# A Mamba layer with a blockwise-FP4 feed-forward on one core: the D x term moved from TensorE products to VectorE, and two rings changed

## The chip, the cores and the metric

One core of a Trainium2 chip runs the whole kernel. The metric is the device time of one execution in microseconds (us), as a median over executions; the profile comes from one further execution. The engines are TensorE (PE; its weight loads are PEld), VectorE (DVE), ScalarE (ACT), GpSimd (POOL) and SyncE (SP), which here only issues DMAs.

## The reference, cut to what matters

x is (4, 1024, 128), float32. d_inner is 256, d_state 16, four convolution taps, one delta a token.

```python
xz = x @ in_proj_w.T + in_proj_b
x_main, z = split(xz, 2)
xc = silu(causal_depthwise_conv(x_main, conv_w) + conv_b)
ssm = xc @ x_proj_w.T + x_proj_b
B, C, delta = ssm[..., :16], ssm[..., 16:32], softplus(ssm[..., -1:])
# for each token t:
h = exp(A * delta_t) * h + delta_t * B_t * x_t      # (256, 16) a sequence
y = sum_n(h * C_t) + D * x_t
# then
y = (y * silu(z)) @ out_proj_w.T + out_proj_b
x1 = layernorm(x + layernorm(y + x) * ln_gamma + ln_beta)
out = layernorm(x1 + ffn(x1))     # ffn: silu(gate) * up, then down; inputs and weights of all
                                  # three products quantised to FP4 in blocks of 16
```

## The kernel before, in words

**Tiling.** The 4 sequences of 1024 tokens are cut into 8 halves of 512 tokens (HALF). A tile j is one state index n of one half g, with 256 channels in two blocks m of 128 partitions: j = 16 g + n, so 128 tiles. For each tile TensorE places delta B x in PSUM (place_dbx, L1076: x_tok times a diagonal selection sel_B of B delta), ScalarE makes dA = exp(A delta) (exp_dA, L594), VectorE runs the recurrence as a scan along the tokens (scan, L801), GpSimd multiplies the states by C (times_C, L440: hs times C_rep into hc), and TensorE adds the result, transposed, into y_ps (sum_states, L1098: rows are tokens).

**Steps and slots.** All engines loop over steps s = 0 to 11. A step has 32 slots u (GpSimd: 16 slots k, two u each). In step s the half g = s-1 is scanned, f = s gets its x_proj, softplus and selections, early = s+1 gets its convolution and z projection, e = s-2 goes through gate, out_proj and two layernorms, e2 = s-3 through the feed-forward, e3 = s-4 through the last layernorm. The order within each engine is written out by hand: each engine goes through its slots in order and waits on semaphores. So an instruction that waits holds up everything behind it on its engine.

**Where D x is added.** At slots 9 and 10 TensorE runs start_y(g, b) (L1083 to L1092): it waits until the gate of the half before has read y_ps (gated), and opens the accumulation of y_ps with products of xc and a diagonal matrix D_diag, 8 matmul instructions for each b. D_diag is built once in the setup (L747). sum_states of tiles 0 to 5 follow at slots 11 to 16, the later ones tile by tile, both lagging behind the scans.

**The way of y out.** ScalarE drains y_ps into y_tok in the next step (drain_y, slots 4 and 5), TensorE transposes it back into y_ps so that partitions are channels (turn_y, slot 6), VectorE multiplies it by silu(z) at slot 7 (gate, L818), and TensorE runs out_proj at slots 11 and 12 (L1125).

**C and delta.** ScalarE drains the 33 rows of x_proj (L563). SyncE stores C to DRAM and loads it spread over the partitions, in four groups of four states a half: load_C(f, q), L308, 1 MB each. C_rep holds 16 states, so a group of half f waits for the multiplies of the same group of half f-1: `hc_ready >= 16(f-1) + 4(q+1)`. hc_ready counts times_C. delta takes the same way, through spread_dt(f): a store of 2 KB (L314), a wait for it, and a load spread over the partitions (L319). GpSimd computes it in softplus(f) at k = 8. ScalarE needs dt_rep for the first tile of the next half at slot 26 (it makes dA three tiles ahead); at the same slot 26, behind it, stands silu_conv(early) (L546), and TensorE's in_proj_z(early) (L1035) at slots 27 and 29 waits for that.

**SyncE's order** in a step, one queue, each with its own wait: load_C(g, 3), store(e3), load_x_epi(e+1), store_C(f), load_C(f, 0), load_x_front(early+1), load_C(f, 1), spread_dt(f), load_C(f, 2):

```python
if early is not None and early + 1 < HALVES:
    sp.wait_ge(xT_filled, early + 1)
    load_x_front(early + 1)
if f is not None:
    load_C(f, 1)
    spread_dt(f)
    load_C(f, 2)
```

**Buffers.** xc has 2 buffers of a half, gate_z 3, C_rep one of 16 states, hs 8 tiles, hc 4, dA 5.

Of the kernel before, what the change touches and what calls it, by code (L numbers as in the profile page):

```python
# [5 lines left out]
ALU = mybir.AluOpType  # L6
ACT = mybir.ActivationFunctionType
# [4 lines left out]
P = 128  # L12
# [13 lines left out]
def mamba_fp4_ffn_kernel(  # L26
# [22 lines left out]
    N = A_log.shape[1]  # L49
# [21 lines left out]
    GROUPS = N // GROUP  # L71
    SEL_RING = 2

    x_halves = x.rearrange("b (h c p) m -> p (b h) c m", p=P, c=CH)
    out_halves = out.rearrange("b (h c p) m -> p (b h) c m", p=P, c=CH)

    with ExitStack() as ctx:
        def sb(name, shape, dt=F32):
            return ctx.enter_context(nc.sbuf_tensor(name, shape, dt))

        def sem(name):
            return ctx.enter_context(nc.semaphore(name))
# [19 lines left out]
        A_neg = sb("A_neg", [P, BLKS, N])  # L102
        D_diag = sb("D_diag", [P, BLKS, P])
        ssm_bias = sb("ssm_bias", [SSM, 1])
# [4 lines left out]
        xT = sb("xT", [P, TAPS - 1 + SEQ])  # L109
        xc = sb("xc", [P, 2, BLKS, HALF])  # L110
        gate_z = sb("gate_z", [P, 3, BLKS, HALF])
# [10 lines left out]

        sel_B = sb("sel_B", [P, SEL_RING, GROUP * CH, P])
        C_rep = sb("C_rep", [P, N, HALF])
        dA = sb("dA", [P, DA_RING, BLKS, HALF])
# [63 lines left out]
        C_stored = sem("C_stored")  # L189
        C_loaded = [sem(f"C_loaded{q}") for q in range(GROUPS)]  # L190
        stored = sem("stored")
# [72 lines left out]

        SET_COLUMNS, SET_TAPS, SET_DVE = 9, 16, 22
        FFW_LINKS = 10 * -(-(FW + FF) // (4 * P))
# [19 lines left out]
        def _(sp):  # L286
# [16 lines left out]
            def load_C(f, q):  # L303
                if q == 0:
                    sp.wait_ge(C_stored, 16 * (f + 1))
                if f > 0:
                    sp.wait_ge(hc_ready, N * (f - 1) + GROUP * (q + 1))
                sp.dma_start(C_rep[:, GROUP * q:GROUP * (q + 1), :].rearrange("p n t -> p (n t)"),  # L308
                             C_dram[f:f + 1, GROUP * q * HALF:GROUP * (q + 1) * HALF].partition_broadcast(P))\
                    .then_inc(C_loaded[q], 16)  # L310

# [66 lines left out]
        def _(pool):  # L378
# [52 lines left out]
            def times_C(j):  # L431
                g, n = j // N, j % N
                if j == 0:
                    pool.wait_ge(ffw_pe, 1)
                if n % GROUP == 0:
                    pool.wait_ge(C_loaded[n // GROUP], 16 * (g + 1))
                if j >= HC_RING:
                    pool.wait_ge(y_added, 2 * (j - HC_RING + 1))
                pool.wait_ge(scanned, 2 * j + 2)
                G.tensor_tensor(hc[:, j % HC_RING, :, :],  # L440
                                hs[:, j % H_RING, :].rearrange("p (m t) -> p m t", m=BLKS),
                                C_rep[:, n:n + 1, :].broadcast_to([P, BLKS, HALF]), ALU.mult).then_inc(hc_ready, 1)

# [80 lines left out]
        def _(act):  # L524
# [15 lines left out]
            def drain_conv(f):  # L540
                act.wait_ge(conv_filled, BLKS * f + 1)
                A.activation(xc[:, f % 2, 0, :], f_ps[:, :], ACT.Identity, bias=conv_bias[:, 0:1]).then_inc(conv_drained, 1)  # L542

            def silu_conv(f):
                act.wait_ge(conv_filled, BLKS * f + 2)
                A.activation(xc[:, f % 2, 1, :], f_ps[:, :], ACT.Silu, bias=conv_bias[:, 1:2]).then_inc(xc_ready, 1)  # L546
                act.wait_ge(conv_drained, f + 1)
                A.activation(xc[:, f % 2, 0, :], xc[:, f % 2, 0, :], ACT.Silu).then_inc(xc_ready, 1)

# [163 lines left out]
        def _(dve):  # L713
# [31 lines left out]
            dve.wait_ge(consts, 6)  # L745
            for n in range(BLKS):
                put(V.tensor_scalar(D_diag[:, n, :], ident[:, :], columns[:, 6 + n:7 + n], None, ALU.mult))  # L747
            dve.wait_ge(set_pe, 3)
# [61 lines left out]
            def linked():  # L810
                dve.wait_ge(dve_chain, links[0])

            def gate(e, m):
                if m == 0:
                    dve.wait_ge(y_turned, e + 1)
                    dve.wait_ge(z_ready, e + 1)
                z = gate_z[:, e % 3, m, :]
                V.tensor_tensor(z, y_ps[:, m, :], z, ALU.mult).then_inc(gated, 1)  # L818
# [103 lines left out]
            for s in range(STEPS):  # L922
# [3 lines left out]
                for u in range(SLOTS):  # L926
# [4 lines left out]
                    if e3 is not None and u == 4:  # L931
                        token_moments(2)
                    if e is not None and u == 7:
                        gate(e, 0)
                        gate(e, 1)
# [33 lines left out]
        def _(pe):  # L969
# [68 lines left out]
            def ssm_by_channel(f):  # L1038
                pe.wait_ge(xc_ready, BLKS * (f + 1))
                pe.wait_ge(z_drained, BLKS * (f + 1))  # L1040
                if f >= 4:
                    pe.wait_ge(out_ready, f - 3)
                for m in range(BLKS):
                    last = T.matmul(f_ps[0:SSM, :], xproj_T[:, m, :], xc[:, f % 2, m, :], start=(m == 0),  # L1044
                                    stop=(m == BLKS - 1))
                last.then_inc(rows_filled, 1)
# [8 lines left out]
            def x_by_token(f, i):  # L1055
                if i == 0:
                    pe.wait_ge(ssm_ready, f + 1)
                else:
                    pe.wait_ge(x_tok_ready, 2 * f + 1)
                for c in range(2):  # L1060
                    for m in range(BLKS):
                        last = T.transpose(f_ps[:, (c * BLKS + m) * P:(c * BLKS + m + 1) * P],
                                           xc[:, f % 2, m, (2 * i + c) * P:(2 * i + c + 1) * P], ident[:, :])
                last.then_inc(tok_filled, 1)
# [17 lines left out]

            def start_y(g, b):  # L1083

                if g > 0:
                    pe.wait_ge(gated, BLKS * (g - 1) + b + 1)
                else:
                    pe.wait_ge(ffw_ready, 4)
                for c in (2 * b, 2 * b + 1):
                    for m in range(BLKS):  # L1090
                        T.matmul(y_slice(c, m), xc[:, g % 2, m, c * P:(c + 1) * P], D_diag[:, m, :],  # L1091
                                 start=(c == 2 * b and m == 0), stop=False, skip_group_check=True)  # L1092

            def sum_states(j, b):
                pe.wait_ge(hc_ready, j + 1)
                for c in (2 * b, 2 * b + 1):
                    for m in range(BLKS):
                        last = T.matmul(y_slice(c, m), hc[:, j % HC_RING, m, c * P:(c + 1) * P], ident[:, :],  # L1098
                                        is_transpose=True, start=False, stop=(j % N == N - 1), skip_group_check=True)
                last.then_inc(y_added, 1)  # L1100
# [84 lines left out]
            for s in range(STEPS):  # L1185
# [3 lines left out]
                for u in range(SLOTS):  # L1189
# [22 lines left out]
                    if f is not None and u == 8:  # L1212
                        ssm_by_channel(f)
                    if g is not None and u in (9, 10):
                        start_y(g, u - 9)
                    if f is not None and u == 10:
# [49 lines left out]
```

## Time and profile before

| | |
|---|---|
| median of 3 runs | 697.72 us (695.73 to 698.41) |
| the profiled execution's own time | 696.87 us |
| its span in the trace | 695.1 us |
| PE busy | 612.0 us (88%) |
| PEld busy | 505.1 us (73%) |
| POOL busy | 484.8 us (70%) |
| DVE busy | 460.6 us (66%) |
| ACT busy | 390.3 us (56%) |
| share of the chain of waits: PE, POOL, DMA, issue, ACT, DVE | 55%, 16%, 11%, 6%, 6%, 5% |

How to read it: busy time counts the instructions of an engine; the span runs from the first to the last record. The chain of waits starts at the last instruction and goes back, at each step to what released it or to the instruction before it on its engine. A start time in a timeline is in us from the span's start. The granted clock of TensorE is 1.00 at 2.4 GHz and 0.50 at 1.2 GHz.

### The profile page before, as it was taken

To read this page: it belongs to the slowest core of one execution; us is meant where nothing else is said; L and a number is where in the kernel's file an instruction comes from. 1 tells how busy PE (TensorE), PEld (TensorE's weight loads), DVE (VectorE), ACT (ScalarE), POOL (GpSimd) and SP (SyncE) were. 2 spreads that over 40 slices of the span, in tenths; PEclk is the share of its full clock that TensorE was granted. 3 is DMA by queue.
4 is the path that set the end of the run, shared out by engine and by line. 5 is a ranking of instruction groups with operands and counts; after the bars stand their busy time and mean duration, and the time that the engine had idled before them with its cause. 6 is when DMAs were issued, how large, how long until landed. Compare 5 with 4: busy or idle time off the path is not lost.

```text
span 695.1 us, 10994 instructions
## 1 busy us (share of the span) xinstructions
PE 612.0 (88%) x4270; PEld 505.1 (73%) x4270; DVE 460.6 (66%) x696; ACT 390.3 (56%) x652; POOL 484.8 (70%) x356
## 2 busy tenths in 40 slices
PE   3857999999999999999999999999997899793513
PEld 2324888897879788888888887979796889682403
DVE  3703656867757975698559866895679678955431
ACT  1247856583759475848485757656673565323331
POOL 1013676978776996699769975998779888974322
PEclk9978999999999999999999999999999999998766
DMA  2008221123112221232104210321023200000000
GB/s 72 15 3 275 76 76 76 62 89 82 61 62 91 64 77 61 60 110 77 61 28 142 76 62 17 135 77 64 17 79 91 104 20 17 0 1 16 0 16 15
DMA packets 25202, 43.92 MB, mean 63 GB/s; under 512 B 6098, under 2 KB 19902, under 8 KB 21054
## 3 DMA queue, kind: packets, MB, share of 16 engines
q1 hardware_dynamic: 25150, 43.22, 18.8%
q8 instruction: 33, 0.54, 0.4%
q14 instruction: 19, 0.16, 0.1%
HBM read 40.84 MB, written 2.38 MB: 62 GB/s over the span
## 4 chain that ended last, share of the span: by engine, by line
PE 55%; POOL 16%; DMA 11%; issue 6%; ACT 6%; DVE 5%; SPq 1%; POOLq 0%; ACTq 0%; DVEq 0%
PE dbx_ps L1076 19%; PE y_ps L1098 7%; DMA dt_dram<-dt_tok 7%; POOL hc L440 7%; PE gr_ps L1144 6%; POOL ff_h L480 4%; PE f_ps L1023 3%; DMA dt_rep<-dt_dram 3%; PE f_ps L1174 3%; PE f_ps L1035 2%; PE f_ps L1044 2%; PE y_ps L1091 2%; PE gr_ps L1157 2%; DVE hs L801 1%; ACT dA L594 1%
## 5 line engine op out<-in xcount | busy, mean ns | idle before, releaser
L440 POOL TENSOR_TENSOR hc<-hs,C_rep 128x1024 f32<-128x1024 f32 x128 | 302.2, 2364 | 104.3 <-DVE hs L801 49.5
L1076 PEld LDWEIGHTS dbx_ps<-sel_B,x_tok 128*128 128x128 f32 x2048 | 254.4, 192 | 61.1 <-issue 32.1
L1076 PE MATMUL dbx_ps<-sel_B,x_tok 128*128 128x128 f32 x2048 | 275.1, 278 | 10.7 <-DVE hs L801 10.4
L801 DVE TENSOR_TENSOR_SCAN hs<-dA,dbx_ps 128x512 f32<-128x512 f32 x128 | 155.0, 1216 | 82.3 <-PE dbx_ps L1076 76.7
L801 DVE TENSOR_TENSOR_SCAN hs<-dA,h_last,dbx_ps 128x512 f32<-128x512 f32 x128 | 162.9, 1276 | 64.4 <-PE dbx_ps L1076 62.2
L594 ACT ACTIVATE dA<-dt_rep,A_neg 128x512 f32<-128x512 f32 x256 | 172.7, 717 | 45.9 <-DMA dt_rep<-dt_dram 23.2
L1098 PE MATMUL y_ps<-ident,hc 128*128 128x128 f32 x1024 | 146.0, 273 | 0.2 <-POOL hc L440 0.2
L1098 PEld LDWEIGHTS y_ps<-ident,hc 128*128 128x128 f32 x1024 | 118.7, 141 | 2.0 <-issue 1.2
L1023 PE MATMUL f_ps<-xT,conv_wT 128*128 128x512 f32 x128 | 69.8, 645 | 2.2 <-ACT xT L538 1.5
L427 POOL TENSOR_SCALAR_AFFINE_SELECT sel_B<-Bdt_tok 128x2048 f32<-128x2048 f32 x32 | 64.3, 2010 | 0.1
L634 ACT ACTIVATE ff_q<-gr_ps 128x352 f32<-128x352 f32 x32 | 14.9, 465 | 66.3 <-PE gr_ps L1144 66.1
L1144 PE MATMUL gr_ps<-ffn_wT,x1qT 128*128 128x352 f32 x128 | 43.7, 464 | 2.8 <-ACT ff_h L635 2.7
L1157 PE MATMUL gr_ps<-ident,ff_q 128*128 128x128 f32 (+1 forms) x96 | 15.9, 311 | 32.9 <-POOL ff_q L490 32.8
L1157 PEld LDWEIGHTS gr_ps<-ident,ff_q 128*128 128x128 f32 (+1 forms) x96 | 12.3, 154 | 34.6 <-issue 17.8
L480 POOL TENSOR_TENSOR ff_h<-ff_h,ff_q 128x704 f32<-128x704 f32 x16 | 26.8, 1679 | 10.9 <-ACT ff_h L639 10.9
L542 ACT ACTIVATE xc<-f_ps,conv_bias 128x512 f32<-128x512 f32 x8 | 5.5, 688 | 45.7 <-PE f_ps L1026 45.7
L1023 PEld LDWEIGHTS f_ps<-xT,conv_wT 128*128 128x128 f32 x128 | 22.3, 208 | 11.7 <-issue 8.6
L1144 PEld LDWEIGHTS gr_ps<-ffn_wT,x1qT 128*128 128x128 f32 x128 | 21.8, 190 | 12.3 <-ACT ff_h L635 5.6
L405 POOL TENSOR_SCALAR sp_low<-sp_exp 128x4 f32<-128x4 f32 x8 | 1.9, 240 | 40.6 <-ACT sp_log L578 40.2
L594 ACT ACT_TABLE_LOAD x23 | 29.5, 1283 | 0.4
L643 ACT ACTIVATE gr_ps<-ff_n_hqT 128x1408 f32<-128x1408 f32 x8 | 10.8, 1349 | 31.1 <-DVE ff_n_hqT L900 31.1
L490 POOL TENSOR_TENSOR ff_q<-ff_q,scale_h 128x704 f32<-128x704 f32 x16 | 22.1, 1389 | 7.0 <-DVE ff_q L912 6.4
(144 smaller groups left out, 685.7 us busy)
## 6 DMA issues: line engine op xcount, KB each, us to landing
C_rep<-C_dram SPq DMA_DIRECT2D x32, 1024.0 KB, 4.9
x_front<-in_L_attn_x_dram SPq DMA_DIRECT2D x8, 256.0 KB, 2.8
dt_rep<-dt_dram SPq DMA_DIRECT2D x8, 256.0 KB, 4.9
x_epi<-in_L_attn_x_dram SPq DMA_DIRECT2D x8, 256.0 KB, 2.9
out_dram<-out_sb SPq DMA_DIRECT2D x8, 256.0 KB, 2.3
hs<-in_L_attn_in_proj_w_dram SPq DMA_DIRECT2D x1, 256.0 KB
C_dram<-ssm_rows SPq DMA_DIRECT2D x8, 32.0 KB, 2.6
hc<-in_L_ffn_w_down_dram SPq DMA_DIRECT2D x1, 176.0 KB, 2.5
```

Of the source, the lines that this page charges most:

```text
L427: G.affine_select(out=sel_B[:, turn % SEL_RING, :, :], in_=b.unsqueeze(2).broadcast_to([P, GROUP * CH, P]), compare_op=ALU.is_equal, fill= ...
L440: G.tensor_tensor(hc[:, j % HC_RING, :, :], hs[:, j % H_RING, :].rearrange("p (m t) -> p m t", m=BLKS), C_rep[:, n:n + 1, :].broadcast_to( ...
L480: G.tensor_tensor(v, v, ff_q[:, 2 * i:2 * i + 2, :], ALU.mult).then_inc(hidden_ready, 1)
L490: G.tensor_tensor(q, q, to_blocks(scale_h[:, 2 * QF * i:2 * QF * (i + 1)]), ALU.mult).then_inc(hq_ready, 1)
L594: A.activation(dA[:, j % DA_RING, m, :], dt_rep[:, g % 2, :], ACT.Exp, scale=A_neg[:, m, n:n + 1]).then_inc(dA_ready, 1)
L801: V.tensor_tensor_scan(h, dA[:, j % DA_RING, m, :], dbx_ps[:, m, :], first, ALU.mult, ALU.add)\
L1023: T.matmul(f_ps[:, :], conv_wT[:, m, tap, :], xT[:, at:at + HALF], start=(tap == 0), stop=False, skip_group_check=True)
L1076: last = T.matmul(dbx_ps[:, m, c * P:(c + 1) * P], x_tok[:, g % 2, c, m * P:(m + 1) * P], sel_B[:, j // GROUP % SEL_RING, n % GROUP * CH + ...
L1098: last = T.matmul(y_slice(c, m), hc[:, j % HC_RING, m, c * P:(c + 1) * P], ident[:, :], is_transpose=True, start=False, stop=(j % N == N - ...
L1144: last = T.matmul(g_ps[:, n, 0:FF], x1qT[:, c * P:(c + 1) * P], ffn_wT[:, n * FF:(n + 1) * FF], start=True, stop=True)
L1157: last = T.transpose(g_ps[0:w, c % 2, i * P:(i + 1) * P], ff_q[:, c, i * P:i * P + w], ident[:, :])
L1174: last = T.matmul(f_ps[:, c * P:(c + 1) * P], hqT[0:w, c, j * P:(j + 1) * P], down_wT[0:w, j, :], start=False, stop=(j == FC - 1), skip_gr ...
```

## The change

D x is added in VectorE, after y has been turned and ahead of the gate: skip_x runs at slot 7, the gate moves to slot 8 and waits for it. start_y and D_diag go. The first sum of states opens the accumulation of y_ps and takes over the wait on gated. xc gets 3 buffers (it is read two steps later now), C_rep holds three groups of four states instead of four, used in turn, and a group waits for the multiplies of the group three turns before it. SyncE's order is unchanged. The rest of the diff replaces `f % 2` by `f % XC_RING` where xc is read or written.

```diff
+    C_RING = 3
+    XC_RING = 3
...
-        D_diag = sb("D_diag", [P, BLKS, P])
...
-        xc = sb("xc", [P, 2, BLKS, HALF])
+        xc = sb("xc", [P, XC_RING, BLKS, HALF])
...
-        C_rep = sb("C_rep", [P, N, HALF])
+        C_rep = sb("C_rep", [P, C_RING * GROUP, HALF])
...
-        C_loaded = [sem(f"C_loaded{q}") for q in range(GROUPS)]
+        C_loaded = [sem(f"C_loaded{q}") for q in range(C_RING)]
...
             def load_C(f, q):
                 if q == 0:
                     sp.wait_ge(C_stored, 16 * (f + 1))
-                if f > 0:
-                    sp.wait_ge(hc_ready, N * (f - 1) + GROUP * (q + 1))
-                sp.dma_start(C_rep[:, GROUP * q:GROUP * (q + 1), :].rearrange("p n t -> p (n t)"),
+                turn = GROUPS * f + q
+                at = GROUP * (turn % C_RING)
+                if turn >= C_RING:
+                    sp.wait_ge(hc_ready, GROUP * (turn - C_RING + 1))
+                sp.dma_start(C_rep[:, at:at + GROUP, :].rearrange("p n t -> p (n t)"),
                              C_dram[f:f + 1, GROUP * q * HALF:GROUP * (q + 1) * HALF].partition_broadcast(P))\
-                    .then_inc(C_loaded[q], 16)
+                    .then_inc(C_loaded[turn % C_RING], 16)
...
             def times_C(j):
-                g, n = j // N, j % N
+                turn = j // GROUP
+                at = GROUP * (turn % C_RING) + j % GROUP
...
-                if n % GROUP == 0:
-                    pool.wait_ge(C_loaded[n // GROUP], 16 * (g + 1))
+                if j % GROUP == 0:
+                    pool.wait_ge(C_loaded[turn % C_RING], 16 * (turn // C_RING + 1))
...
-            for n in range(BLKS):
-                put(V.tensor_scalar(D_diag[:, n, :], ident[:, :], columns[:, 6 + n:7 + n], None, ALU.mult))
...
+            def skip_x(e, m):
+
+                if m == 0:
+                    dve.wait_ge(y_turned, e + 1)
+                link(V.scalar_tensor_tensor(y_ps[:, m, :], xc[:, e % XC_RING, m, :], columns[:, 6 + m:7 + m], y_ps[:, m, :],
+                                            ALU.mult, ALU.add))
+
             def gate(e, m):
                 if m == 0:
-                    dve.wait_ge(y_turned, e + 1)
+                    linked()
                     dve.wait_ge(z_ready, e + 1)
...
                     if e is not None and u == 7:
+                        skip_x(e, 0)
+                        skip_x(e, 1)
+                    if e is not None and u == 8:
                         gate(e, 0)
                         gate(e, 1)
...
-            def start_y(g, b):
-
-                if g > 0:
-                    pe.wait_ge(gated, BLKS * (g - 1) + b + 1)
-                else:
-                    pe.wait_ge(ffw_ready, 4)
-                for c in (2 * b, 2 * b + 1):
-                    for m in range(BLKS):
-                        T.matmul(y_slice(c, m), xc[:, g % 2, m, c * P:(c + 1) * P], D_diag[:, m, :],
-                                 start=(c == 2 * b and m == 0), stop=False, skip_group_check=True)
-
             def sum_states(j, b):
+
+                g, n = j // N, j % N
+                if n == 0:
+                    if g > 0:
+                        pe.wait_ge(gated, BLKS * g)
+                    else:
+                        pe.wait_ge(ffw_ready, 4)
                 pe.wait_ge(hc_ready, j + 1)
...
-                                        is_transpose=True, start=False, stop=(j % N == N - 1), skip_group_check=True)
+                                        is_transpose=True, start=(n == 0 and c == 2 * b and m == 0),
+                                        stop=(n == N - 1), skip_group_check=True)
...
-                    if g is not None and u in (9, 10):
-                        start_y(g, u - 9)
```

## Rows read from the trace of the kernel before

**Rows 1.** Window: length, busy of PE, PEld, DVE, ACT, POOL, granted clock, DMA share, GB/s

```profile
349.30:422.40 73.10, 72.93 (x533) 61.76 (x532) 54.29 (x80) 48.36 (x85) 60.31 (x44) 1.00 0.21 73
```

**Rows 2.** The chain of waits, same step: start us, us, what

```profile
377.15 10.59 DMA dt_dram<-dt_tok
...
392.07 0.72 ACT dA L594
...
394.11 0.70 ACT xc L546
...
394.85 1.13 PE f_ps L1035 x2
```

**Rows 3.** The waits: who waited for whom, us in total, times, longest us

```profile
ACT dA L594 <- DMA dt_rep<-dt_dram: 23.2, 8, 3.4
```

**Rows 4.** Timeline of TensorE in that step: start us, us, instruction

```profile
355.07 1.06 PE L1091 MATMUL y_ps<-D_diag,xc 128*128 128x128 f32 x8
355.96 1.06 PE L1076 MATMUL dbx_ps<-sel_B,x_tok 128*128 128x128 f32 x8
...
360.10 1.04 PE L1098 MATMUL y_ps<-ident,hc 128*128 128x128 f32 x8
```

**Rows 5.** VectorE: durations of L871 (ns, min/median/max), then its timeline

```profile
L871 DVE SCALAR_TENSOR_TENSOR y_tok<-gr_ps,y_tok x8: 665/667/692, 183.1 to 650.0; 128x512 f32<-128x512 f32 x8
...
351.47 1.26 DVE L818 TENSOR_TENSOR gate_z<-y_ps,gate_z 128x512 f32<-128x512 f32 x2
352.65 1.21 DVE L801 TENSOR_TENSOR_SCAN hs<-dA,dbx_ps 128x512 f32<-128x512 f32 x1
355.34 1.22 DVE L801 TENSOR_TENSOR_SCAN hs<-dA,dbx_ps 128x512 f32<-128x512 f32 x1 [1.47 <-PE dbx_ps L1076]
```

**Rows 6.** GpSimd's multiplies by C, the whole run: ns, min/median/max

```profile
L440 POOL TENSOR_TENSOR hc<-hs,C_rep x128: 2346/2362/2388, 63.6 to 616.7; 128x1024 f32<-128x1024 f32 x128
```

**Rows 7.** Timeline of SyncE's DMA issues in that step

```profile
375.38 0.33 SPq L308 DMA_DIRECT2D C_rep<-C_dram  x1
```

**Rows 8.** Timeline of GpSimd: the fifth, the eighth, the eleventh and twelfth multiply

```profile
361.27 2.36 POOL L440 TENSOR_TENSOR hc<-hs,C_rep 128x1024 f32<-128x1024 f32 x1 [5.26 <-PE y_ps L1098]
...
373.00 2.36 POOL L440 TENSOR_TENSOR hc<-hs,C_rep 128x1024 f32<-128x1024 f32 x1
...
386.11 4.69 POOL L440 TENSOR_TENSOR hc<-hs,C_rep 128x1024 f32<-128x1024 f32 x2
```

**Rows 9.** Timelines of SyncE, GpSimd, ScalarE, TensorE, step s = 1

```profile
95.39 0.37 SPq L314 DMA_DIRECT2D dt_dram<-dt_tok  x1
...
108.70 2.35 POOL L440 TENSOR_TENSOR hc<-hs,C_rep 128x1024 f32<-128x1024 f32 x1 [1.17 <-DVE hs L801]
...
110.95 0.72 ACT L594 ACTIVATE dA<-dt_rep,A_neg 128x512 f32<-128x512 f32 x1 [2.15 <-DMA dt_rep<-dt_dram]
...
113.25 0.69 ACT L546 ACTIVATE xc<-f_ps,conv_bias 128x512 f32<-128x512 f32 x1 [0.27 <-PE f_ps L1026]
...
115.91 1.02 PE L1035 MATMUL f_ps<-xT,z_wT 128*128 128x512 f32 x2
```

**Rows 10.** Timelines of ScalarE and TensorE, step s = 7 and the slot after it

```profile
538.29 1.95 ACT L594 ACTIVATE dA<-dt_rep,A_neg 128x512 f32<-128x512 f32 x3 [3.04 <-DMA dt_rep<-dt_dram]
...
550.07 0.66 PE L1133 MATMUL gr_ps<-ident,y_tok 128*128 128x128 f32 x4 [1.73 <-POOL y_tok L474]
```

**Rows 11.** A window of the tail, and four pieces of the chain of waits

```profile
644.00:648.00 4.00, 0.00 (x0) 0.00 (x0) 3.51 (x5) 2.02 (x5) 0.32 (x1) 0.50 0.00 0
...
66.82 2.07 PE f_ps L1035 x2
...
397.31 0.66 PE gr_ps L1157 x6
...
399.29 0.86 PE f_ps L1035 x2
...
649.59 1.51 PE gr_ps L1157 x6
```

More of the change, by code:

```diff
@@ L263, in mamba_fp4_ffn_kernel @@
         out_ready = sem("out_ready")
-        SET_COLUMNS, SET_TAPS, SET_DVE = 9, 16, 22
+        SET_COLUMNS, SET_TAPS, SET_DVE = 9, 16, 20
         FFW_LINKS = 10 * -(-(FW + FF) // (4 * P))
@@ L441, in times_C @@
                                 hs[:, j % H_RING, :].rearrange("p (m t) -> p m t", m=BLKS),
-                                C_rep[:, n:n + 1, :].broadcast_to([P, BLKS, HALF]), ALU.mult).then_inc(hc_ready, 1)
+                                C_rep[:, at:at + 1, :].broadcast_to([P, BLKS, HALF]), ALU.mult).then_inc(hc_ready, 1)
             def rsqrt(e, n):
@@ L541, in drain_conv @@
                 act.wait_ge(conv_filled, BLKS * f + 1)
-                A.activation(xc[:, f % 2, 0, :], f_ps[:, :], ACT.Identity, bias=conv_bias[:, 0:1]).then_inc(conv_drained, 1)
+                A.activation(xc[:, f % XC_RING, 0, :], f_ps[:, :], ACT.Identity, bias=conv_bias[:, 0:1]).then_inc(conv_drained, 1)
             def silu_conv(f):
                 act.wait_ge(conv_filled, BLKS * f + 2)
-                A.activation(xc[:, f % 2, 1, :], f_ps[:, :], ACT.Silu, bias=conv_bias[:, 1:2]).then_inc(xc_ready, 1)
+                A.activation(xc[:, f % XC_RING, 1, :], f_ps[:, :], ACT.Silu, bias=conv_bias[:, 1:2]).then_inc(xc_ready, 1)
                 act.wait_ge(conv_drained, f + 1)
-                A.activation(xc[:, f % 2, 0, :], xc[:, f % 2, 0, :], ACT.Silu).then_inc(xc_ready, 1)
+                A.activation(xc[:, f % XC_RING, 0, :], xc[:, f % XC_RING, 0, :], ACT.Silu).then_inc(xc_ready, 1)
             def drain_z(f, m):
@@ L1043, in ssm_by_channel @@
                 for m in range(BLKS):
-                    last = T.matmul(f_ps[0:SSM, :], xproj_T[:, m, :], xc[:, f % 2, m, :], start=(m == 0),
+                    last = T.matmul(f_ps[0:SSM, :], xproj_T[:, m, :], xc[:, f % XC_RING, m, :], start=(m == 0),
                                     stop=(m == BLKS - 1))
@@ L1062, in x_by_token @@
                         last = T.transpose(f_ps[:, (c * BLKS + m) * P:(c * BLKS + m + 1) * P],
-                                           xc[:, f % 2, m, (2 * i + c) * P:(2 * i + c + 1) * P], ident[:, :])
+                                           xc[:, f % XC_RING, m, (2 * i + c) * P:(2 * i + c + 1) * P], ident[:, :])
                 last.then_inc(tok_filled, 1)
```

## The prediction

> **What bounds the kernel now.** I read the busy times by step first. A full step takes one sequence half through the scans in 73.1 us; in the one shown TensorE is busy for 72.93 of 73.10 us at a granted clock of 1.00, GpSimd, the next, for 60.31 [rows 1]. So in such steps a TensorE instruction removed is time gained, and any wait that TensorE meets is time lost one for one.
>
> The chain of waits of that step then shows a second path without slack [rows 2]. What is to be seen in it: the store of dt_tok to DRAM takes 10.59 us, the spread back over the partitions fills the time up to 392.07, when ScalarE makes one exp; then it loads a table and runs the Silu of the convolved x (to 394.81), and TensorE's z projection (L1035) starts 0.04 us after that Silu ends. The waits say the same from ScalarE's side: in all 8 halves exp L594 waits for dt_rep, up to 3.4 us each time and 23.2 us in all [rows 3]. ScalarE works through its queue in order, so the Silu at slot 26 (silu_conv) and the z projection of slot 27 stand behind dt_rep, although neither needs dt.
>
> **The change part by part.**
>
> (a) start_y goes: 16 matmul instructions a half in two groups of 8; what follows the first group starts 0.89 us after it (355.07 to 355.96) [rows 4], and the second is alike. That is about 1.8 us a step on a saturated TensorE. Behind it the placing of dBx at slot 11 now arrives before the scan of slot 9, which ends at 355.34 + 1.22 = 356.56 [rows 5]; I take off 0.3 us. Gain 1.5 us x 8 = 12 us (bounds 8 and 14.3).
>
> (b) skip_x comes: two scalar_tensor_tensor of 128x512 from PSUM and SBUF on VectorE. The nearest form took 0.67 us [rows 5], so 1.35 us a half, 10.7 us in all, at slot 7 where gate stood. The gate moves behind the scan of slot 8. In the step shown skip_x would run from 351.5 to 352.8, the scan of slot 8 to 354.0, the gate to 355.3, the scan of slot 9 starts at 355.34 as now: it had waited 1.47 us for TensorE [rows 5]. The gated z is wanted by out_proj at slot 11 and, new, by the first sum of states there; the first sum stands at 360.10 [rows 4] and would come at about 358.6. Cost 0. If that cover (1.47 us of idle VectorE, some 3 us ahead of slot 11) were gone, it would cost up to 1.4 us x 8 = 11 us. In the last half, with no scans, the 1.35 us lie beside the feed-forward work of the half before; also 0, at most 1.4 us.
> VectorE's new pair reads one SBUF and one PSUM operand while GpSimd multiplies. All 128 of GpSimd's multiplies took 2.35 to 2.39 us, whatever VectorE ran beside them [rows 6], so I add nothing there. The Trainium skill (SBUF — State Buffer, Who interferes with whom) has a rule that could speak against moving work to VectorE: a VectorE instruction with two SBUF inputs and a reading GpSimd instruction block one another for a whole instruction. By that rule a blocked pair would add up to 16 x 0.67 = 10.7 us to GpSimd, but the tensor inputs here are one of SBUF and one of PSUM, for which the same section expects no contention.
>
> (c) The two D_diag instructions of the setup go: two smaller than the 0.67 us form, once; at most 1.3 us, taken as 0.
>
> (d) xc in three buffers: nothing waits for it now and nothing is made to. The first sum of states takes over the wait on gated. Cost 0.
>
> (e) C_rep in three groups instead of four. This decides. A load now waits for the group three turns before it instead of four:
> - load_C(g,3), ahead of store(e3), load_x_epi and store_C in SP's queue, waits for the fourth multiply of step s instead of the end of the step before. The fifth multiply starts at 361.27 [rows 8] and the fourth lies before it, so store(e3) moves by a few us, and nothing in the steps waits for it; x_epi and store_C wait for events of slots 9 to 12 anyway. Its data are wanted at the thirteenth multiply. Cost 0.
> - load_C(f,0) waits for the eighth multiply instead of the fourth, x_front queues behind it; both are wanted in the next step. Cost 0.
> - load_C(f,1) waits for the **twelfth** multiply instead of the eighth, and spread_dt(f), the two DMAs of dt, is queued right behind it on SP.
> - load_C(f,2) waits for the sixteenth; wanted half a step later. Cost 0.
>
> The third one in numbers. Now load_C(f,1) is issued at 375.38, when the eighth multiply ends (373.00 + 2.36) [rows 7, 8]. The twelfth ends at 386.11 + 4.69 = 390.80 [rows 8]. dt was ready at about 377.1 and its store went out at 377.15 [rows 2]; it would go out some 0.4 us behind the load, at 391.2: 14.1 us later. That stretch of GpSimd has no idle time to win back: it starts when the first sum of states frees a buffer (361.27, after 5.26 us of waiting for TensorE) [rows 8]. Both it and TensorE's arrival at slot 27 move with (a) alike. The round trip from store to landed spread is 14.9 us here (377.15 to 392.07) [rows 2] and 15.6 us for f = 1 (95.39 to 110.95) [rows 9]. The C load of 1 MB will now run 0.4 us instead of 1.8 us ahead of it: bounds -0.3 and +1.4 us, taken +0.5, since for f = 1 the load ran only 1 us ahead and the trip was 0.7 us longer. So ScalarE stands until about 407.5, and TensorE stands at slot 27 for 14.1 + 0.5 = **14.6 us** a step. TensorE takes its queue in order, so nothing behind slot 27 can start; VectorE finishes tiles 12 to 13, GpSimd too, and both stop. Being ahead earns nothing, since the next stretch is TensorE's own.
> The same holds for four steps (f = 3 to 6). For f = 1 the twelfth multiply ends at 108.70 + 2.35 = 111.05, the store went out at 95.39 and would go out at 111.4: 16.0 us later, of which 1.9 us are slack (the Silu of L546 ends at 113.94, L1035 starts at 115.91 behind other work) [rows 9]; f = 2 is alike. Again 14.6 us each. Six steps: 87.6 us.
> For f = 7 no next half is being prepared, so no Silu stands behind dt_rep. What does is step_of_x1 and drain_hqT. dt_rep was there at 538.29 and would be at 552.8. Behind it ScalarE has three exp, the step and the first drain_hqT (some 3.5 us), and then TensorE has two groups of dBx, two half sums, six transposes and a residual product (some 4 us) ahead of x1q's transposes (L1133): about 560.3 instead of 550.07 [rows 10], 10.2 us. Sum 97.8 us.
>
> (f) **The clock.** After such a standstill TensorE resumes at the lower level (1.2 GHz): in the tail, after a long stretch without work, the granted clock was 0.50, and 6 transposes took 1.51 us instead of 0.66; early in the run a pair of L1035 took 2.07 us instead of 0.86 [rows 11]. Two such groups of transposes and what follows them lost about 2.1 us, the pair and the dBx behind it about 1.6 us. Seven standstills at 1.8 us: 12.6 us (bounds 0 and 15).
>
> Sum: 97.8 + 12.6 - 12.0 = +98.4 us on the profiled execution's own 696.87 us (span 695.1): 795.3. The median of the runs shown is 0.85 us above that execution: 796.
>
> **The rivals.**
> 1. *dt is queued late but not felt (faster).* The place is SP's queue ahead of spread_dt. If the twelfth multiply were over by the time dt_tok is (377 in the step shown), or if ScalarE had 14 us in hand, only (a) would be left: 697.7 - 12 = 686. For it: GpSimd has 12.8 us of idle time in the step [rows 1]. Against: dt_tok is ready 13.7 us before the twelfth multiply ends [rows 2, 8], and ScalarE waits for dt_rep already now [rows 3]. From about 1.5 us of lateness a step, what (a) saves, no gain is left. Chance 0.04.
> 2. *The queues run ahead and swallow most of it.* Then not the Silu but the first scan of the next half counts. It starts at 405.4 now; with dt_rep at 407.5 it would be 2.9 us late, 20 us over seven steps: 697.7 + 20 - 12 = 706. For it: tiles are prepared up to three ahead and GpSimd has four multiplies and four other pieces to do after its twelfth, about as long as the round trip. Against: the Silu stands between exp and TensorE [rows 2]. Chance 0.06; a further 0.03 that gain and loss about meet.
> 3. *Something more stands behind dt.* The delayed TensorE delays GpSimd's next twelfth multiply beyond what moves with it (a clock that stays low for longer, contention of C loads with the round trip at the full 1.4 us): some 3 us more a step, 817. Chance 0.10.
> 4. *The wait isn't what it says*, as C_loaded's counts let a load pass early: excluded by the code, since the wait is on hc_ready alone, and it is a constant for each turn.
>
> **How the numbers follow.** Forecast as worked out 0.77, rivals 0.04, 0.06, 0.03 and 0.10. Its own bounds: stalls of 13.8 to 16 us in six steps and 8 to 12 us in the last, clock 0 to 15 us, gain 8 to 14 us: about 773 to 815. The ends don't all meet, so the range is 776 to 815, which leaves out rivals 1 and 2 and the upper end of 3. About 0.5% is what a measurement of this kernel can tell from no change. Slower by more than that: 0.77 + 0.10 + 0.06 = 0.93; within it 0.03; faster 0.04.
>
> **What would show it.** Right: step length about 87.5 us instead of 73.1; in SP's rows dt_dram goes out within 0.5 us of a C_rep load that follows the twelfth multiply; ScalarE's wait for dt_rep grows from 23 to above 100 us in total; TensorE waits about 14 us, seven times, at L1035 (at the last at L1157 or L1133); the clock is at 0.50 right after; gate and out_proj wait for no one. Wrong: a dt_dram store soon after dt_tok, TensorE's waits at L1035 under 3 us, a sum of states that waits for gated, or GpSimd's multiplies longer than 2.39 us.

## The result and the profile after

The changed kernel takes **801.06 us** (median of 6 runs, 797.79 to 802.84) against 696.46 us (median of 6 runs) before: ratio 1.150, 95% interval 1.146 to 1.154. That is 104.6 us slower; the sum of the prediction was 98.4 us. The profiled execution's span is 797.0 us, 101.9 us longer than before's.

The window of one step of the changed kernel, from one x_epi load to the next, is read like rows 1 (length, busy time of PE, PEld, DVE, ACT, POOL, granted clock, DMA share, GB/s):

```profile
421.01:509.42 88.41, 73.45 (x516) 61.42 (x515) 55.96 (x83) 48.53 (x84) 60.35 (x44) 0.92 0.18 61
```

The step has grown from 73.1 [rows 1] to 88.41 us. TensorE is no longer busy throughout: 15 us are without work, and its busy time didn't fall by the 1.8 us of start_y but rose by 0.5 us, at a mean clock of 0.92.

Where TensorE stands idle shows in the chain of waits of that step, which answers to rows 2 and 8:

```profile
446.67 2.37 POOL hc L444
...
449.05 0.33 SPq L311
...
449.42 11.71 DMA dt_dram<-dt_tok
...
461.15 3.78 DMA dt_rep<-dt_dram
...
464.95 0.72 ACT dA L598
...
465.69 1.28 ACT L550
466.98 0.70 ACT xc L550
...
467.72 2.07 PE f_ps L1047 x2
469.80 1.71 PE dbx_ps L1088 x8
```

A chain of engine, queue, DMA, DMA, engine, engine: the twelfth multiply ends, SyncE issues the load of C that waited for it, and 0.37 us later the store of dt. In the kernel before, that store waited for dt_tok alone. Here dt had been ready since shortly after the eighth multiply. GpSimd's timeline gives that moment, 435.19 us (434.99 + 0.20), 14.2 us before the store:

```profile
434.99 0.20 POOL L416 TENSOR_TENSOR dt_tok<-sp_max,sp_low 128x4 f32<-128x4 f32 x1
```

Then the same round trip, exp, table load and Silu as before, and TensorE's timeline shows the standstill at the z projection. The first line is the kernel before, where it waited 0.17 us at the same place; the others are the changed kernel:

```profile
394.85 1.13 PE L1035 MATMUL f_ps<-xT,z_wT 128*128 128x512 f32 x2 [0.17 <-ACT xc L546]
...
452.89 0.60 PE L1106 MATMUL y_ps<-ident,hc 128*128 128x128 f32 x4
467.72 2.07 PE L1047 MATMUL f_ps<-xT,z_wT 128*128 128x512 f32 x2 [14.24 <-ACT xc L550]
469.59 1.91 PE L1088 MATMUL dbx_ps<-sel_B,x_tok 128*128 128x128 f32 x8
```

The waits over the whole run (who waited for whom, total us, times, longest), against rows 3. The first line is again the kernel before:

```profile
PE f_ps L1035 <- ACT xc L546: 5.2, 5, 3.4
...
ACT dA L598 <- DMA dt_rep<-dt_dram: 128.3, 8, 19.1
...
PE f_ps L1047 <- ACT xc L550: 89.1, 8, 14.8
...
PE gr_ps L1166 <- ACT ff_n_hqT L652: 11.8, 1, 11.8
```

ScalarE's wait for dt_rep rose from 23.2 to 128.3 us. TensorE stands for 89.1 us at the z projection (5.2 us before) and 11.8 us, once, at a transpose that waits for ScalarE's drain; this is while f = 7, the last half, is prepared. Together that is 95.7 us more than before.

### The profile page after: what moved, and what is told of

It reads as the page before. It is cut to its first block, busy times and chain, and to the rows that moved or that the text cites. A ratio compares the mean times of both kernels' runs of the same rounds, so it can differ in the third digit from the quotient of the medians.

```text
span 797.0 us, 10769 instructions
## 1 busy us (share of the span) xinstructions
PE 614.6 (77%) x4142; PEld 502.3 (63%) x4142; DVE 470.9 (59%) x710; ACT 390.2 (49%) x652; POOL 484.6 (61%) x356
## 4 chain that ended last, share of the span: by engine, by line
PE 48%; DMA 16%; POOL 11%; ACT 10%; DVE 9%; issue 5%; SPq 1%; DVEq 0%; POOLq 0%; ACTq 0%
PE dbx_ps L1088 18%; DMA dt_dram<-dt_tok 11%; PE y_ps L1106 7%; POOL hc L444 7%; PE gr_ps L1153 5%; DMA dt_rep<-dt_dram 4%; DVE hs L803 4%; PE f_ps L1035 3%; PE f_ps L1047 3%; PE f_ps L1183 3%; ACT dA L598 3%; POOL ff_h L484 2%; PE gr_ps L1166 2%; PE f_ps L1056 1%; ACT L550 1%
## 5 line engine op out<-in xcount | busy, mean ns | idle before, releaser
L1088 PEld LDWEIGHTS dbx_ps<-sel_B,x_tok 128*128 128x128 f32 x2048 | 261.7, 197 | 68.4 <-issue 36.7
L1088 PE MATMUL dbx_ps<-sel_B,x_tok 128*128 128x128 f32 x2048 | 281.1, 283 | 14.2 <-DVE hs L803 13.4
L598 ACT ACTIVATE dA<-dt_rep,A_neg 128x512 f32<-128x512 f32 x256 | 172.3, 715 | 151.4 <-DMA dt_rep<-dt_dram 128.3
L1106 PE MATMUL y_ps<-ident,hc 128*128 128x128 f32 x1024 | 148.1, 275 | 0.0
L1106 PEld LDWEIGHTS y_ps<-ident,hc 128*128 128x128 f32 x1024 | 120.8, 143 | 1.6 <-issue 1.2
L1047 PE MATMUL f_ps<-xT,z_wT 128*128 128x512 f32 x32 | 23.7, 833 | 89.9 <-ACT xc L550 89.1
L1047 PEld LDWEIGHTS f_ps<-xT,z_wT 128*128 128x128 f32 x32 | 6.0, 235 | 92.4 <-ACT xc L550 90.8
L1153 PEld LDWEIGHTS gr_ps<-ffn_wT,x1qT 128*128 128x128 f32 x128 | 21.8, 190 | 12.3 <-ACT ff_h L639 5.6
```

Of the source, the lines that this page charges most:

```text
L598: A.activation(dA[:, j % DA_RING, m, :], dt_rep[:, g % 2, :], ACT.Exp, scale=A_neg[:, m, n:n + 1]).then_inc(dA_ready, 1)
L1047: T.matmul(f_ps[:, :], z_wT[:, m * P:(m + 1) * P], xT[:, at:at + HALF], start=True, stop=True)\
L1088: last = T.matmul(dbx_ps[:, m, c * P:(c + 1) * P], x_tok[:, g % 2, c, m * P:(m + 1) * P], sel_B[:, j // GROUP % SEL_RING, n % GROUP * CH + ...
L1153: last = T.matmul(g_ps[:, n, 0:FF], x1qT[:, c * P:(c + 1) * P], ffn_wT[:, n * FF:(n + 1) * FF], start=True, stop=True)
```

## The experiments

The kernel before ran beside them, in three batches, at medians of 695.05 to 695.9 us. Times below are medians; differences between kernels of different batches are uncertain by about 1 us for that reason. A standstill is a stretch in which TensorE waits without work.

**c3_only: the ring of three alone.**

```diff
 # in the kernel before: load_C, C_loaded, C_rep and times_C as in the change
+    C_RING = 3
 # start_y, D_diag and xc with two buffers stay
```

Expected: 

> The kernel before with the ring of three groups of C alone; D x stays in TensorE products and xc keeps two buffers. Theory (the dt store is queued behind a load that waits for the twelfth multiply): the whole loss is here, without the 12 us that start_y gives back, so 12 us more than the changed kernel: about 801 + 12 = 813 us (807 to 819), TensorE waits some 14.5 us at the z projection in six steps. Rival (moving D x to VectorE costs something as well, or more than it saves): below 801 us.

Measured: 805.15 us, ratio 1.157 (1.153 to 1.161), 109.8 us slower than before. In its profile TensorE waits 89.4 us at the z projection (up to 15.1 us) and 12.7 us at the last half's transpose. So the loss is all here. But it is only 4.1 us slower than the changed kernel, not 12 (5.2 us when each is taken against the kernel before of its own batch, 109.8 against 104.6): moving D x gives back less than half of what the prediction had.

**dt_first: one line moved on SyncE.**

```diff
                 if f is not None:
-                    load_C(f, 1)
                     spread_dt(f)
+                    load_C(f, 1)
                     load_C(f, 2)
```

Expected: 

> The changed kernel with one line moved on SyncE: spread_dt(f) ahead of load_C(f, 1). Rings of three and D x on VectorE stay. Theory: all of the loss is gone, what remains is the gain of start_y, 12 us (8 to 14): 684 us (681 to 688), dt_dram goes out right after dt_tok, TensorE waits less than 3 us at the z projection. Rival (the ring of three costs by itself, as C comes late for the multiplies): above 700 us, and GpSimd's multiplies wait for C_rep. Rival (skip_x and the later gate cost): 690 to 700 us.

Measured: 690.73 us, ratio 0.992 (0.989 to 0.995). With both rings of three in place the whole loss is gone, so the smaller ring costs nothing that the waits show; GpSimd waits for C_rep only once, in the opening, as before (16.0 us against 17.0). SyncE's timeline, against rows 7:

```profile
370.01 0.34 SPq L311 DMA_DIRECT2D C_rep<-C_dram  x1
370.40 0.43 SPq L289 DMA_DIRECT2D x_front<-in_L_attn_x_dram  x1
371.72 0.36 SPq L317 DMA_DIRECT2D dt_dram<-dt_tok  x1
381.85 0.33 SPq L322 DMA_DIRECT2D dt_rep<-dt_dram  x1
385.55 0.33 SPq L311 DMA_DIRECT2D C_rep<-C_dram  x1
```

The store of dt now goes out 0.03 us after dt_tok; the load that waits for the twelfth multiply stands behind it and holds up nothing. The step is 71.85 us. But 690.7 is above the expected 681 to 688 and in the range of the second rival: the 12 us of (a) are too much, or (b) isn't free.

**before_dt_first: the same line moved in the kernel before.**

Expected: 

> The kernel before with the same line moved: spread_dt(f) ahead of load_C(f, 1). Theory: dt is ready only 1.8 us after the load goes out, and the first round trip, with no load ahead, was 14.95 us as well, so nothing changes: 696 us, ratio 0.997 to 1.002. Rival (the load of 1 MB in front lengthens the trip): up to 1.5 us a step shorter, of which TensorE gets what it waited at the z projection, under 0.7 us a step: 692 us.

Measured: 696.1 us, ratio 1.001 (0.999 to 1.003): no change that can be told. Its steps are 72.6 instead of 73.1 us, though, as the rival had it: ScalarE's wait for dt_rep falls to 16.0 us. What the steps gain doesn't show in the median. Against this kernel dt_first is 5.4 us faster, and that is what the move of D x brings where nothing is late. The two rings of three are in that difference as well; they weren't run apart from the move in this order. Step by step the profiles give 0.8 to 1.05 us in each full step, and the step from 7 into 8 is 0.7 us longer.

**silu_first: the Silu ahead of the exp that waits for dt.** In the changed kernel, on ScalarE:

```diff
                 for u in range(SLOTS):
                     k, m = u // 2, u % 2
+                    if early is not None and early > 1 and u == 26:
+                        silu_conv(early)
                     ahead = tile_at(s, k + DA_AHEAD)
                     if ahead is not None:
                         exp_dA(ahead, m)
...
-                    if early is not None and early > 1 and u == 26:
-                        silu_conv(early)
```

Expected: 

> The changed kernel with one thing moved on ScalarE: at slot 26 silu_conv runs ahead of the exp that waits for dt_rep. Theory (what stands behind dt in ScalarE's queue holds TensorE): TensorE passes slot 27 and stands at slot 29, whose z projection waits for drain_z of slot 28, still behind the exp. It does some 5 us of work before it stands: the stall shrinks from about 14.8 to about 10 us in six steps, 801 - 29 = 772 us (766 to 780). Rival (the first scan of the next half, with dt_rep late, is what counts): no change, 801 us. Rival (only the Silu stands behind it): near 701 us.

Measured: 775.3 us, ratio 1.113 (1.110 to 1.117), 25.8 us less than the changed kernel. TensorE's waits moved to the z projection that waits for drain_z:

```profile
PE f_ps L1047 <- ACT gate_z L556: 59.5, 7, 10.1
...
PE f_ps L1047 <- ACT xc L550: 4.2, 2, 3.4
```

Six standstills of 9.4 to 10.1 us are left, as expected. So TensorE doesn't need dt itself there; it needs what stands behind dt on ScalarE. With rival 2 of the prediction (only the first scan of the next half counts) nothing would have changed.

**dt_late10: half the lateness.** dt_first with one wait more:

```diff
+                    sp.wait_ge(hc_ready, N * (f - 1) + 10)
                     spread_dt(f)
                     load_C(f, 1)
```

Expected: 

> The kernel dt_first (690.7 us) with one wait more on SyncE: spread_dt(f) waits for the tenth multiply of the step, with no load of C in front. The store goes out 7.0 us later than dt_tok allows, half of the lateness of the changed kernel. Theory (lateness passes one for one onto TensorE, less 0.5 us of slack in four steps and 2 us in two, and every standstill costs the low clock on top): 4 x 6.5 + 2 x 5 + 3 = 39 us of standing and 7 x 1.8 = 13 us for the clock: 743 us (737 to 748). Rival (the lateness passes, but a shorter standstill costs no clock): 730 us. Rival (the cost has a threshold, the first microseconds are swallowed): under 720 us.

Measured: 734.12 us, ratio 1.057 (1.054 to 1.060), 43.4 us more than dt_first, between the theory and its first rival. The waits at the z projection are 34.5 us, less 4.1 us that dt_first has in its opening, and 3.8 us at the transpose: 34.2 us of standing instead of the 39 expected; the round trip was shorter here (the store took 7.8 us in the step shown, with the load before it issued 8.3 us earlier). Of the medians' 43.4 us 9.2 us remain; of the 46.7 us between the two profiled spans, to which the waits belong, 12.5 us. If all of it is the clock, that is 1.3 to 1.8 us for each of seven standstills. In the step shown TensorE's first pair of L1048 after 5.3 us took 2.08 us, the low level's duration:

```profile
421.70 2.08 PE L1048 MATMUL f_ps<-xT,z_wT 128*128 128x512 f32 x2 [5.28 <-ACT xc L551]
```

Five of the six pairs behind these standstills took 2.07 to 2.08 us; the sixth, after 3.43 us without work, took 1.13 us, the high level's duration. So half the lateness costs 43.4 of 110.3 us, most of it standing, and a threshold of many microseconds, the second rival, is excluded. How much lateness below 7 us would be free, no run shows.

**warm: TensorE kept at work during the standstill.** In the changed kernel, ahead of the z projection:

```diff
+                    if early is not None and e2 is not None and u == 27:
+                        pe.wait_ge(h_rounded, 2 * (e2 + 1))
+                        for i in range(14):
+                            T.matmul(g_ps[:, 0, :], ident[:, :], x1_ring[:, e2 % 2, :], start=True, stop=True)
```

Expected: 

> The changed kernel (with its late dt) plus work for TensorE during the standstill: in steps 3 to 6, ahead of the z projection of slot 27, 14 matmuls of 128x512 into a PSUM bank that nobody reads, 12 us of the 14.2 us that it stands. Their result is not used. Theory (the standstill also costs because TensorE resumes at the lower clock; in the changed kernel's profile the first 6.3 us behind it lost 2.2 us): the granted clock stays at 1.00, the first L1047 pair takes 1.02 instead of 2.07 us, and 4 x 2.2 = 9 us come back: 792 us, ratio to the kernel before 1.138. Rival (the slow resumption is hidden, since other engines bound that stretch): 801 us.

Measured: 792.93 us, ratio 1.140 (1.137 to 1.143): 8.1 us less than the changed kernel with 56 more matmuls (two instructions each), at four standstills, 2.0 us each. In the two profiles the four steps are 6.5 us shorter together, 1.6 us each. TensorE's timeline in the first of these steps and, behind it, in the same step as above:

```profile
278.22 12.18 PE L1243 MATMUL gr_ps<-x_ring,ident 128*128 128x512 f32 x28
293.23 1.13 PE L1047 MATMUL f_ps<-xT,z_wT 128*128 128x512 f32 x2 [2.83 <-ACT xc L550]
...
451.11 12.18 PE L1243 MATMUL gr_ps<-x_ring,ident 128*128 128x512 f32 x28
465.43 1.42 PE L1047 MATMUL f_ps<-xT,z_wT 128*128 128x512 f32 x2 [2.14 <-ACT xc L550]
```

In three of the four steps the pair takes 1.13 us instead of 2.07, as long as in the kernel before, so the clock stayed up. In the fourth, the last one shown, it takes 1.42 us and the clock wasn't at 1.00 behind it (0.84 from 467.5 to 473.8); that step is only 0.5 us shorter than in the changed kernel (87.93 against 88.41). The empty time ahead of the pair doesn't tell them apart: it is 2.14 us there and 1.90 to 2.83 us in the other three. So the theory held in the time and in three of four steps; why the fourth lost the clock stays open.

**skip_twice: the pair of skip_x doubled** in dt_first (the diff repeats the two calls, with a wait between the pairs).

Expected: 

> The kernel dt_first with the pair of skip_x run twice, so it adds 2 D x; everything else is as there. 1.35 us of VectorE work more at slot 7. The recorded step said that skip_x costs nothing for its cover of 1.47 us of idle VectorE. In dt_first's profile skip_x, scan, gate and scan now stand nearly back to back (0.18 us idle), so the cover of the first pair is used up. Theory: a second pair is paid in part: 1.35 - 0.2 of idle - 0.5 that TensorE waits for x_tok at slot 14 anyway = 0.6 us a step, 5 us: 696 us. Rival (VectorE has room, cost 0): 691 us. Rival (all of it on the path): 701 us.

Measured: 702.95 us, ratio 1.012 (1.009 to 1.014), 12.2 us more than dt_first: the third reading, and more than 1.35 us x 8. Measured from one x_epi load to the next, the steps are 72.2 to 72.7 instead of 71.6 to 71.9 us, but the one from step 7 into step 8 is 73.9 instead of 70.0 us, the opening up to the third load is 4 us longer in this execution, and the tail 2.4 us. VectorE after the doubled pair:

```profile
352.09 2.84 DVE L820 SCALAR_TENSOR_TENSOR y_ps<-xc,columns,y_ps 128x512 f32<-128x512 f32 x4
354.83 1.22 DVE L803 TENSOR_TENSOR_SCAN hs<-dA,dbx_ps 128x512 f32<-128x512 f32 x1
355.96 1.26 DVE L828 TENSOR_TENSOR gate_z<-y_ps,gate_z 128x512 f32<-128x512 f32 x2
357.14 2.32 DVE L803 TENSOR_TENSOR_SCAN hs<-dA,dbx_ps 128x512 f32<-128x512 f32 x2
```

No idle time is left in it; TensorE's dBx products beside it wait 0.26 and 0.79 us for scans.

**no_skip: dt_first without skip_x** (the two calls removed, the gate waits for y_turned itself).

Expected: 

> The kernel dt_first (690.7 us) without skip_x, so D x is left out altogether; the gate stays at slot 8. It prices the first pair of skip_x as skip_twice priced the second (12.2 us). Theory (the first pair fits into VectorE's idle time in the steps bound by TensorE, but not in step 8 and in the tail, where VectorE is on the chain): 3 to 4 us: 687 us. Rival (skip_x is free, as the prediction had it, and the missing gain is all ScalarE's): 690.7 us. Rival (it costs as much as the second pair): 679 us.

Measured: 687.22 us, ratio 0.988 (0.985 to 0.990), 3.5 us less than dt_first: about that is what the first pair costs. Full steps are as long with it as without (71.6 to 72.0 us in both). The spans of the two profiles differ by 4.7 us: 1.3 us lie in the step from 7 into 8 (68.7 against 70.0 us) and 1.7 us in the tail, but another 1.3 us lie ahead of the first x_epi load, where skip_x hasn't run yet, so an error of that size is in each such difference. In dt_first's tail one wait is skip_x's own: out_proj waits for the gate behind it, as it does for 0.5 us or less in the kernel before and in no_skip.

```profile
624.05 2.05 PE L1134 MATMUL gr_ps<-out_wT,gate_z 128*128 128x128 f32 x16 [1.34 <-DVE gate_z L827]
```

**ln_later: ScalarE's Ln moved** from slot 11 to slot 17 in dt_first.

```diff
-                act.wait_ge(sp_chain, 3 * f + 3)
-                A.activation(sp_log[:, :], sp_exp[:, :], ACT.Ln, bias=1.0).then_inc(sp_ready, 1)
+
+            def log_of_ssm(f):
+                act.wait_ge(sp_chain, 3 * f + 3)
+                A.activation(sp_log[:, :], sp_exp[:, :], ACT.Ln, bias=1.0).then_inc(sp_ready, 1)
...
+                    if f is not None and u == 17:
+                        log_of_ssm(f)
```

Expected: 

> The kernel dt_first with one step moved on ScalarE: the Ln of the softplus, with its table load and the reload of Exp (2.8 us), runs at slot 17, behind the drains of x_tok and xT, instead of slot 11. Theory (the gain of start_y fell short because TensorE, now 1.8 us earlier, waits at slot 14 for ScalarE's drain of x_tok): the wait at L1074 (6.1 us in total) goes, and 0.7 to 0.9 us a step come back: 690.7 - 6 = 685 us (683 to 687). Rival (GpSimd's softplus or the exps then wait for ScalarE): no change or slower than 691 us.

Measured: 693.10 us (688.53 to 696.19, 12 runs), ratio 0.996 (0.993 to 0.998): not faster than dt_first, so the expectation failed as a whole. The profile splits it: steps of 71.1 to 71.3 us instead of 71.6 to 71.9 and no wait at the second x_by_token (the second of TensorE's two groups that turn xc into x_tok, L1074), but the first x_epi load goes out at 56.7 instead of 53.6 us. In the opening the moved Ln comes later and nothing hides it: the store of dt goes out at 48.00 instead of 45.21 us. The profiled execution took 690.04 us and the others up to 696.19 us, at a granted clock of 0.957 against 0.944 over the whole run; the opening doesn't explain that part of the median. The wait that the move removes is this one, in dt_first's timelines of TensorE and ScalarE. The third line is the same drain in before_dt_first, where ScalarE waited for TensorE:

```profile
362.85 0.66 PE L1074 MATMUL f_ps<-ident,xc 128*128 128x128 f32 x4 [0.53 <-ACT x_tok L588]
...
362.22 0.58 ACT L588 ACTIVATE x_tok<-f_ps 128x512 f32<-128x512 f32 x1
...
367.81 0.60 ACT L584 ACTIVATE x_tok<-f_ps 128x512 f32<-128x512 f32 x1 [0.36 <-PE f_ps L1062]
```

**ln_f1 and ln_f1_silu.** The same with the first half's Ln back at slot 11 (`u == (17 if f > 0 else 11)`), and then with the Silu moved as in silu_first.

Expected: 

> The kernel ln_later with the Ln of the first half back at slot 11; from the second half on it stays at slot 17. In ln_later's profile steps 3 to 6 took 71.1 us against 71.8 us in dt_first, but the opening took 3 us more, since nothing runs beside the Ln there. Theory: both together: 690.7 - 5 = 686 us (684 to 688). Rival (ln_later's median of 693.1 us shows that the move is worth nothing): 690 us or more.

Expected: 

> The kernel ln_f1 with silu_conv ahead of the exp at slot 26 as in silu_first. With dt no longer late, ScalarE waits up to 2.8 us for dt_rep ahead of the Silu, and TensorE has 0.5 us of slack there. Theory (steps of 71.1 us are TensorE's own work, nothing waits at slot 27): no change against ln_f1, within 1 us. Rival (some steps still meet the late dt): 1 to 3 us faster.

Measured: ln_f1 688.0 us (685.2 to 688.1), ratio 0.987 (0.984 to 0.990); ln_f1_silu **685.78 us** (684.65 to 686.74), ratio 0.985 (0.982 to 0.988). Steps 3 to 6 are 71.04 to 71.10 us in the latter, 71.06 to 71.47 in the former. In the step of 71.47 us TensorE still waited 0.17 us at the z projection, so the rival has a small part in it; the 2.2 us between the medians lie close to what the runs of one kernel differ by. Both beat the kernel before and the changed one.

## Why the prediction was right, and where it wasn't

The loss came the way that was forecast, from the queue behind the load of C. What missed is **(a)** with **(b)**: +104.6 us were measured and +98.4 forecast, and a gain of 12 us came out as 4.1 (c3_only against the changed kernel) to 5.4 us (before_dt_first against dt_first), below the lower bound of 8 that the prediction gave it. That alone is 6.6 to 7.9 us, more than the whole difference of 6.2 us. The standing of TensorE was overrated by 2.1 us, and this hid a part of the error: to that extent the sum is better than its terms.

- *(e), the dt store behind the load of C.* Forecast: 14.1 us later than before, measured 14.2 us from dt_tok to store. The load is issued at the twelfth multiply's end, the store 0.37 us behind it (0.4 forecast). c3_only puts the loss in this part of the change, dt_first in the order of two lines: with dt ahead, a ring of three and D x on VectorE together are faster than the kernel before.
- *The round trip, +0.5.* 15.5 us (449.42 to 464.95) against 14.9 [rows 2], 0.6 us more.
- *What stands behind dt.* 14.6 us in six steps and 10.2 us in the last, 97.8 in sum, were forecast; the waits grew by 83.9 and 11.8 us, 95.7. The six steps were overrated by 0.6 us each (14.0), the last half was underrated by 1.6 us. silu_first showed that it is ScalarE's order and not the scans' need; it was 3 us from its expectation.
- *(f), the clock.* 1.8 us for each standstill forecast. In the step shown, the z projection, dBx, half a sum and the six transposes behind the standstill take 5.0 us to the next dBx (467.72 to 472.73) and 2.95 us in the kernel before (394.85 to 397.80), 2.1 us more. warm gives 1.6 to 2.0 us each, dt_late10 1.3 to 1.8 us behind shorter ones.
- *(a), start_y.* The instructions went, and up to slot 12 TensorE did come 1.6 us earlier: from x_proj (L1056) to the first x_by_token it is 9.80 us in dt_first, 11.39 in before_dt_first. Then 0.7 us were lost again (4.66 against 3.97 us to the second one), because the second x_by_token waits for ScalarE's drain of x_tok, which stands behind the Ln and two table loads there. The wait at that place is 6.1 us in dt_first's run and 2.7 us in before_dt_first's. The prediction looked at VectorE's cover alone and took 0.3 us off; the other engine that TensorE meets in those slots was ScalarE, and its own slack ahead of that drain was 0.36 us, the time that it waits for TensorE there in before_dt_first. ln_f1 gets 2.7 us back. With the 3.5 us of (b) this comes close to the 6.6 us that were missing.
- *(b), skip_x at cost 0.* Right for the full steps, wrong in step 8 and the tail: about 3.5 us (no_skip). The bound "at most 1.4 us" for the last half was there and was not put in the sum; out_proj's wait of 1.34 us is that term. Each skip_x took 0.75 us and not the 0.67 us of the nearest form, whose output went to SBUF instead of PSUM. GpSimd's multiplies were not slowed: 2.34 to 2.39 us, as in rows 6.
- *(c), (d) and the other loads of C*: nothing in any run speaks against 0. They were not measured one by one; D x in VectorE with a ring of four groups was not tried.
- *Rivals.* 1 (not felt) and 2 (swallowed) gave 686 and 706 us and are excluded by the result. With the wait gone, dt_first stays at 690.7 us; only with two more moves, in ln_f1_silu, is rival 1's 686 us reached. Rival 3 (something more stands behind dt, 817 us) gave too much: the steps are 88.4 us and not the forecast 87.5, but the round trip was as forecast, and the 0.9 us fit what (a) gained less (0.5 to 0.7 us a step) and 0.3 us more for the clock.

A balance: 95.7 us of standing + 11 to 15 us of the clock (seven times 1.6 to 2.1) - 4.1 to 5.4 us of D x gives 101 to 106 us, against 104.6 us between the medians and 101.9 us between the two profiled spans.

## What to carry to other kernels

A smaller ring moves a load's wait to a later event; what decides is not whether that load still comes in time (it did, everywhere) but what is queued behind it on the issuing engine. Read the in-order queue past each wait that a change moves, and follow the first late transfer to the engine that waits for it, and again to everything behind that instruction. When work is taken off the engine that bounds, look up which engine it will meet next and how long that one's own slack is, in the very slots: 1.8 us removed from a step shortened a full step by 0.8 to 1.05 us, and 5.4 us over eight halves are 0.7 us each.

## What the runs showed of the hardware

- The store of dt, 2 KB in 512 elements of 4 bytes, took 10.5 to 12.3 us in the changed kernel, 0.4 us behind a 1 MB load on the same queue (seven of the eight halves), 9.1 to 11.5 us in dt_first, where another load is issued 0.6 to 1.7 us ahead (seven halves), and 8.0 to 10.0 us in before_dt_first with no load of C directly in front. The store of C, 32 KB, landed 2.6 us (median) after its issue, so the bytes aren't what the store of dt costs.
- TensorE's granted clock came down to 0.50 within the standstill and the first 3 us after it ran there. These windows of the changed kernel (columns as above) show it:

```profile
453.00:457.00 4.00, 0.49 (x5) 0.25 (x3) 2.15 (x4) 0.00 (x0) 3.80 (x3) 1.00 0.03 0
457.00:461.00 4.00, 0.00 (x0) 0.00 (x0) 0.00 (x0) 0.00 (x0) 2.62 (x2) 0.67 0.00 0
461.00:465.00 4.00, 0.00 (x0) 0.00 (x0) 0.00 (x0) 0.05 (x1) 0.00 (x0) 0.50 0.17 66
467.70:470.70 3.00, 2.98 (x8) 1.95 (x9) 0.00 (x0) 2.97 (x4) 0.00 (x0) 0.50 0.00 0
```

  Adding 12 us of useless matmuls to each of four standstills made the kernel 8.1 us faster. The Trainium skill (TensorE: Matmul & The Clock Gate, HAM oscillation — how this bites in real kernels) tells of a matmul kernel in which the wait for a DMA in each K-tile brings the clock down, so that the return is paid once a tile and not once a run. The trace agrees: in the changed kernel the low level follows each of the seven standstills (six pairs of L1047 at 2.07 us, six transposes at 1.51 us), at about 2 us each.
